# Gate and up of the paged experts from high and low parts, in three fp32r matmuls each

### Which function is being tuned?

```python
h = jnp.einsum('td,efd->etf', xt, fc1_w) + fc1_b[:, None, :]      # t 8192 tokens, d 128, f 256, e 15
xh, g = (h[..., :F], h[..., F:])                                  # F = 128
a = jax.nn.gelu(g, approximate=False) * xh * geglu_mult[:, None, :]
yexp = jnp.einsum('etf,edf->etd', a, fc2_w) + fc2_b[:, None, :]
y = jnp.einsum('etd,te->td', yexp, comb)                          # 3 weights of each token are not 0
```

### What was edited?

x and the gate and up weights of a page are split into a high part (rounded to fp32r) and a low part (the rest, also fp32r). ScalarE makes the high parts, VectorE the low part of x, GpSimd the low part of the weights. Each of gate and up is then high x high, high x low and low x high, summed in PSUM. The new tiles lie in space of other stages; some semaphores are merged.

```diff
-    xT = [mem.xcT, mem.o_sb]
+    xh = [mem.qk[:, 0, :], mem.kstage[:, 0:2, :].rearrange("p j t -> p (j t)")]
+    xl = [mem.qk[:, 1, :], mem.kstage[:, 2:4, :].rearrange("p j t -> p (j t)")]
+    high, low = (m[:, 0:2 * RING, :].rearrange("p (r i) f -> p r i f", i=2) for m in mem.wu)
 ...
     def tensor(pe, beside):
         def transpose_x(n):
             if n:
-                pe.wait_ge(xT_ready, n)
+                pe.wait_ge(x_lo, n)
 ...
+        def three(out, n, i):
+            hi, lo = high[:, n % RING, i, :], low[:, n % RING, i, :]
+            nc.tensor.matmul(out, hi, xh[n % 2], start=True, stop=False)
+            nc.tensor.matmul(out, hi, xl[n % 2], start=False, stop=False)
+            return nc.tensor.matmul(out, lo, xh[n % 2], start=False, stop=True)
+
         def gate(n):
-            pe.wait_ge(w_loaded[n % RING], 16 * (n // RING + 1))
-            pe.wait_ge(xT_ready, n + 1)
+            pe.wait_ge(w_ready, 2 * n + 1)
+            pe.wait_ge(x_lo, n + 1)
             if n >= 2:
                 pe.wait_ge(act_done, n - 1)
-            nc.tensor.matmul(gate_ps[n % 2], w[:, n % RING, 0:P], xT[n % 2][:], start=True, stop=True)\
-                .then_inc(gate_done, 1)
+            three(gate_ps[n % 2], n, 0).then_inc(gate_done, 1)
 
         def up(n):
 ...
-            nc.tensor.matmul(up_ps[n % 2], w[:, n % RING, P:2 * P], xT[n % 2][:], start=True, stop=True)\
-                .then_inc(up_done, 1)
+            three(up_ps[n % 2], n, 1).then_inc(up_done, 1)
 
         def down(n):
-            pe.wait_ge(w_scaled, n + 1)
+            pe.wait_ge(w_ready, 2 * n + 2)
 ...
     def scalar(act, beside):
-        def copy_xT(n):
-            act.wait_ge(xT_done, n + 1)
+        def high_x(n):
+            act.wait_ge(xT_done, n + 2)
             if n >= 2:
                 act.wait_ge(up_done, n - 1)
-            nc.scalar.copy(xT[n % 2][:], x_ps[:, :]).then_inc(xT_ready, 1)
+            nc.scalar.copy(xh[n % 2], x_ps[:, :]).then_inc(x_hi, 1)
+
+        def high_w(n):
+            act.wait_ge(w_loaded[n % RING], 16 * (n // RING + 1))
+            if n >= RING:
+                act.wait_ge(up_done, n - RING + 1)
+            nc.scalar.copy(high[:, n % RING].rearrange("p i f -> p (i f)"), w[:, n % RING, 0:2 * P]).then_inc(w_hi, 1)
 ...
         for n in range(PAGES):
             if n:
                 copy_y(n - 1)
             if n + 2 < PAGES:
-                copy_xT(n + 2)
+                high_x(n + 2)
             if n + 1 < PAGES:
                 activate(n + 1)
+            if n + 2 < PAGES:
+                high_w(n + 2)
 ...
     def vector(dve, beside):
+        def low_x(n):
+            dve.wait_ge(x_hi, n + 1)
+            if n >= 2:
+                dve.wait_ge(up_done, n - 1)
+            nc.vector.tensor_tensor(xl[n % 2], x_ps[:, :], xh[n % 2].bitcast(F32), ALU.subtract).then_inc(x_lo, 1)
 ...
         for n in range(PAGES):
+            if n + 2 < PAGES:
+                low_x(n + 2)
             if n:
                 copy_y(n - 1)
 ...
     def gpsimd(pool, beside):
         def load(n):
             if n >= RING:
                 pool.wait_ge(yT_ready, n - RING + 1)
                 pool.wait_ge(hidden, n - RING + 1)
+                pool.wait_ge(w_hi, n - RING + 1)
 ...
+        def low_w(n):
+            pool.wait_ge(w_loaded[n % RING], 16 * (n // RING + 1))
+            pool.wait_ge(w_hi, n + 1)
+            if n >= RING:
+                pool.wait_ge(up_done, n - RING + 1)
+            nc.gpsimd.tensor_tensor(low[:, n % RING].rearrange("p i f -> p (i f)"), w[:, n % RING, 0:2 * P],
+                                    high[:, n % RING].rearrange("p i f -> p (i f)").bitcast(F32), ALU.subtract)\
+                .then_inc(w_ready, 1)
+
         def scale(n):
-            pool.wait_ge(w_loaded[n % RING], 16 * (n // RING + 1))
             nc.gpsimd.tensor_scalar(w[:, n % RING, 2 * P:3 * P], w[:, n % RING, 2 * P:3 * P],
-                                    w[:, n % RING, WBIAS + 2:WBIAS + 3], None, ALU.mult).then_inc(w_scaled, 1)
+                                    w[:, n % RING, WBIAS + 2:WBIAS + 3], None, ALU.mult).then_inc(w_ready, 1)
 
         pool.wait_ge(chain, LISTED)
         for n in range(RING - 1):
             load(n)
         for n in range(PAGES):
+            low_w(n)
             scale(n)
             if n + RING - 1 < PAGES:
                 load(n + RING - 1)
```

More of the change, by code:

```diff
@@ L1963, in expert_pages @@
     RING = 4
-    tables, chain, turned, compact = (sem(n) for n in ("tables", "chain", "turned", "compact"))
+    tables, constants_in = sort_done["padded"]
+    constants_in += 16 * 3
+    chain, compact = sem("chain"), sem("compact")
     x_loaded, w_loaded, stored = ([sem(f"{n}{i}") for i in range(k)] for n, k in
                                   (("x_loaded", RING), ("w_loaded", RING), ("stored", 2)))
-    w_scaled, xT_done, xT_ready = sem("w_scaled"), sem("xT_done"), sem("xT_ready")
+    w_hi, w_ready, xT_done, x_hi, x_lo = (sem(n) for n in ("w_hi", "w_ready", "xT_done", "x_hi", "x_lo"))
     gate_done, up_done, act_done, hidden, down_done = (sem(n) for n in ("gate_done", "up_done", "act_done", "hidden", "down_done"))
@@ L1996, in load @@
             if n >= RING:
-                sp.wait_ge(xT_done, n - RING + 1)
+                sp.wait_ge(xT_done, n - RING + 2)
             row = sp.value_load(rows[1:2, n:n + 1], min_val=0, max_val=EXPERTS[0] * REGION - FN)
@@ L2008, in sync @@
         sp.dma_start(pidx[:], dram["pidx"]).then_inc(tables, 16)
-        sp.wait_ge(*sort_done["padded"])
+        sp.wait_ge(tables, constants_in)
         for s, v in sort_done["sorted"]:
@@ L2063, in tensor @@
         pe.wait_ge(chain, CHAIN)
-        nc.tensor.transpose(x_ps[0:32, 0:P], page[:], mem.ident[:]).then_inc(turned, 1)
+        nc.tensor.transpose(x_ps[0:32, 0:P], page[:], mem.ident[:]).then_inc(xT_done, 1)
         pe.wait_ge(chain, LISTED)
@@ L2101, in copy_y @@
                                  bias=w[:, n % RING, WBIAS + 3:WBIAS + 4]).then_inc(yT_ready, 1)
-        copy_xT(0)
-        copy_xT(1)
+        high_w(0)
+        high_w(1)
+        high_x(0)
+        high_x(1)
         activate(0)
@@ L2135, in page_table @@
             dve.wait_ge(*sort_done["placed"])
-            dve.wait_ge(tables, 16 * 3)
+            dve.wait_ge(tables, constants_in)
             nc.vector.memset(page[:], 0.0)
@@ L2163, in page_table @@
             nc.vector.tensor_tensor(page[:, 1:2], offset[:], inside[:], ALU.mult).then_inc(chain, 1)
-            dve.wait_ge(turned, 1)
+            dve.wait_ge(xT_done, 1)
             nc.vector.tensor_copy(rows[:], x_ps[0:32, 0:P]).then_inc(chain, 1)
@@ L2183, in vector @@
         page_table()
+        low_x(0)
+        low_x(1)
         multiply(0)
         for n in range(PAGES):
+            if n + 2 < PAGES:
+                low_x(n + 2)
             if n:
```

### What did one profiled run look like?

One profiled execution on the slowest core, in us unless ns is written; L12 is line 12 of the kernel. 1 busy time (PEld: TensorE's weight loads), 2 busy tenths in 40 slices (PEclk: granted clock), 3 DMA queues, 4 the chain that ended last, 5 costly groups with the idle time before them and its releaser, 6 DMA issues. The chain is left out here.

```text
span 1840.7 us, 42711 instructions
## 1 busy us (share of the span) xinstructions
PE 1593.3 (87%) x13077; PEld 1228.1 (67%) x13077; DVE 1278.1 (69%) x3581; ACT 1058.8 (58%) x1906; POOL 947.0 (51%) x1075
## 2 busy tenths in 40 slices
PE   7999999966666669999388888888769999999998
PEld 6889888843333335555277777777657777777776
DVE  3999999976555425544278777777768777777865
ACT  3777777743333235555266767676655656566564
POOL 4444444347777733333455555555315555565554
PEclk9999999997777779999589999999989999999999
DMA  3334333432222257777244444444420010110100
GB/s 82 95 92 101 101 94 94 120 131 83 83 79 75 83 158 211 209 211 210 88 106 121 120 110 128 105 125 115 121 84 18 18 35 18 34 34 17 34 12 24
DMA packets 173363, 173.80 MB, mean 94 GB/s; under 512 B 20912, under 2 KB 137264, under 8 KB 173008
## 3 DMA queue, kind: packets, MB, share of 16 engines
q1 hardware_dynamic: 157008, 135.10, 26.2%
q0 software_dynamic: 16256, 37.51, 7.8%
HBM read 85.24 MB, written 53.74 MB: 76 GB/s over the span
## 5 line engine op out<-in xcount | busy, mean ns | idle before, releaser
L1554 POOL TENSOR_TENSOR ff_hl<-probs,ff_hh 128x512 fp32r<-128x512 f32 x128 | 166.4, 1300 | 198.6 <-ACT ff_hh L1258 198.6
L1943 POOL DMA_INDIRECT sorted<-s_xn,s_posu x192 | 186.5, 971 | 64.5 <-issue 56.7
L878 POOL DMA_INDIRECT parts<-paged,slot_now x192 | 185.0, 964 | 54.0 <-issue 51.6
L416 PE MATMUL bank<-qk,wd 128*128 128x256 f32 x1024 | 192.7, 312 | 20.0 <-DVE qk L695 6.6
L570 ACT ACTIVATE probs<-probs 128x1024 f32<-128x1024 f32 x128 | 137.2, 1072 | 104.8 <-DVE probs L733 97.1
L442 PE MATMUL bank<-kst,qst 128*128 128x256 f32 x1024 | 164.2, 304 | 33.1 <-DVE probs L733 31.8
L416 PEld LDWEIGHTS bank<-qk,wd 128*128 128x128 f32 x1024 | 141.8, 195 | 49.7 <-ACT kstage L560 17.4
L442 PEld LDWEIGHTS bank<-kst,qst 128*128 128x128 f32 x1024 | 139.8, 194 | 45.2 <-DVE probs L733 26.6
L1252 ACT ACTIVATE probs<-bank 128x512 f32<-128x512 f32 x176 | 105.1, 597 | 89.6 <-PE bank L1124 85.8
L455 PE MATMUL bank<-ident,probs 128*128 128x128 f32 x1024 | 138.0, 279 | 14.4 <-ACT probs L570 13.7
L577 ACT COPY probsT<-bank 128x512 f32<-128x512 f32 x256 | 138.5, 597 | 8.6 <-PE bank L455 4.4
(11 more groups left out here) (261 smaller groups left out, 4434.3 us busy)
## 6 DMA issues: line engine op xcount, KB each, us to landing
kst<-kstage SPq DMA_DIRECT2D x256, 128.0 KB
p_x<-sorted SPq DMA_DIRECT2D x62, 256.0 KB, 2.7
paged<-p_y SPq DMA_DIRECT2D x62, 256.0 KB, 3.6
p_w<-in_wpage POOLq DMA_DIRECT2D x62, 194.0 KB, 3.5
ctx<-in_ctx SPq DMA_DIRECT2D x64, 128.0 KB, 2.5
x<-xnew SPq DMA_DIRECT2D x64, 128.0 KB
x<-in_x SPq DMA_DIRECT2D x32, 128.0 KB, 2.2
xres<-in_x SPq DMA_DIRECT2D x32, 128.0 KB
```

Of the source, the lines that this page charges most:

```text
L416: last = nc.tensor.matmul(out, mem.stack[:, i, part, 2 * (n % 2) + jj, :], mem.qk[:, part, i * AN:(i + 1) * AN], start=(part == 0), stop=( ...
L878: nc.gpsimd.indirect_dma_start(out=mem.parts[:, h.u, t, k, :], out_offset=None, in_=dram["paged"], in_offset=bass.IndirectOffsetOnAxis(ap= ...
L1554: nc.gpsimd.tensor_tensor(hl[b % LAG], hid[:, n], hh[b % LAG].bitcast(F32), ALU.subtract).then_inc(h_lo, 1)
L1943: nc.gpsimd.indirect_dma_start(out=dram["sorted"], in_=xn[:, g % RING, t, :], in_offset=None, out_offset=bass.IndirectOffsetOnAxis(ap=posu ...
```

### How long did it take before?

| what | before |
|---|---|
| time, median of 3 runs (lowest to highest) | 1842.97 us (1839.78 to 1844.9) |
| profiled execution: time, span | 1842.44 us, 1840.7 us |
| mean granted TensorE clock of the span | 0.939 |
| first and last weight load of the page stage issued | 653.1 us, 867.0 us |
| 560 to 640 us (sorting): TensorE busy, granted clock | 51.09 of 80 us, 0.73 |
| 700 to 760 us (pages): TensorE, VectorE, ScalarE, GpSimd busy, granted clock | 60.00, 33.48, 32.59, 20.32 of 60 us, 1.00 |
| 760 to 820 us (pages): the same | 60.00, 29.05, 31.46, 21.41 of 60 us, 1.00 |

### What was predicted before the run?

One serial loop per page was taken as the bound: 1.75 + 1.27 + 0.58 + 0.41 + 1.81 + 0.65, 6.5 us against 3.45; 58 pages add 175 us, 2018 us, or 2080 at clock 0.73. Forecast 2065 us, range 2005 to 2175.

### What happened to the run time?

The edit cost 13.2% of the run time.

| | before | after |
|---|---|---|
| time, median (lowest to highest), 4 runs each | 1843.93 us (1839.78 to 1846.96) | 2086.16 us (2084.41 to 2092.81) |
| ratio to before, 95% interval | | 1.1322 (1.1288 to 1.1356) |
| profiled execution: time, span | 1842.44 us, 1840.7 us | 2085.72 us, 2083.8 us |
| mean granted clock of the span | 0.939 | 0.897 |
| first start to last start of down's matmuls (62 pages) | 667.2 to 880.4 us | 664.4 to 1123.5 us |

The kernel became 13.2% slower, 242 us. The pages took 459.1 us in place of 213.2, which is 245.9 us more, so all of the loss lies in the page stage. First the page of after: the engines' busy time and part of the 40 slices.

A forecast was written before the change was run, and what follows sets the result against it.

The forecast's parts named there:

- The direction: Whole kernel: slower with chance 0.95, within 0.3% 0.01, faster 0.04.
- the cause: Page stage: low_w(n + 1) stands behind load(n + 3), which waits for copy_y(n - 1); each page becomes one serial loop.
- The loop's sum: Page stage: one page's serial steps add to 6.5 us at full clock, 7.5 us at clock 0.73.
- copy_y to load: Page loop: from copy_y's end to the load's issue, 1.27 us.
- load 0.60: Page loop: the load's issue on GpSimd, 0.58 us.
- low_w 0.74: Page loop: GpSimd's subtraction, about 0.65 us, half of the 1.30 us of a 128x512 subtraction.
- Waking TensorE: Page loop: waking TensorE takes up to 0.41 us.
- from down to the end of copy_y: Page loop: from down's start to the end of copy_y, 1.75 us.
- from gate to down: Page loop: gate to down on TensorE, 2.15 - 0.34 = 1.81 us.
- The clock: Page stage: at granted clock 0.73, TensorE's 2.9 us of work in the loop cost 1.1 us more, giving 2080 us.
- the saving on the other side: Page stage: if low_w ran ahead of the load's wait, 62 x 0.34 us saved would give about 1822 us.
- fit beside: Page stage: casts and the subtraction of x on ScalarE and VectorE fit beside TensorE's work; no size given.

### Why was the prediction right, but for the saving?

The direction and the cause came out as forecast, and the time within the range: 2065 us was predicted (2005 to 2175), 2086.16 measured, a ratio of 1.1322 to before.

**The main cause is a wait, made by the order of one engine's program.** low_w(n + 1), GpSimd's subtraction for the next page's weights, stands behind the load of weights for page n + 3; that load waits until ScalarE has added the bias of page n - 1 (copy_y), which waits for TensorE's down product of page n - 1; and the change makes TensorE's gate of page n + 1, which runs ahead of the next down, wait for low_w(n + 1). With the subtraction moved ahead of the load in GpSimd's program, and all else of the change kept, the kernel took 1842.06 us. With the loads moved to SyncE's program instead, 1845.12 us. With nothing of the change but the wait put into the kernel before (gate waits for what stands behind the load), 2079.84 us (one run) against 1843.63. The same work costs no more than the old in one order and 242 us more in the other.

GpSimd was busy for 13.45 of 60 us in the slowed stage, against 20.32 before: less busy, and yet the engine that held the others. An engine's busy share doesn't show that it is on the path; its place in a chain of waits does. The Trainium skill, page "TensorE: Matmul & The Clock Gate", section "Architectural detail: the array is 16× 32×32, not 1× 128×128", says that GpSimd's queue is strictly first in, first out in each of its cores. The trace agrees: low_w starts 0.02 us after the load's issue ends (825.79 + 0.58, 826.39), although its weights had landed at 812.12 and their high part was done at 821.34.

**The loop's sum** came out near the forecast, in part by luck. The prediction added up the steps of one page to 6.5 us at full clock, and to 7.5 at a clock of 0.73. The 58 pages whose load waits took 7.74 us in the mean (with the last three, 7.53), at a granted clock of 0.77 between 700 and 1100 us. The steps that the clock does not touch were close: copy_y to load 1.23 us in one page of after (forecast 1.27), load 0.60 (0.58), low_w 0.74 (0.65). Two others missed, to opposite sides. Waking TensorE took 0.05 us, not the 0.41 that served as a bound. And the two stretches with TensorE's work, from down to the end of copy_y and from gate to down, took 5.1 us in the mean, where 3.56 at full clock and 1.1 for the lower clock make 4.7. The prediction had TensorE idle for about half of the time; it was busy for 254.12 of those 400 us.

**The clock** was rightly expected to fall, but it fell in most pages and not in all. In one page TensorE had stood still for 2.92 us when gate began; the second and third product started 0.42 us apart (lower level, 1.2 GHz), and only within up did the spacing shrink towards the 0.23 of the upper level (2.4 GHz). From gate to down took 3.33 us there instead of the 1.81 forecast at full clock. In the next page TensorE had stood still for 2.91 us, and yet the spacing was 0.23, gate to down took 1.94 us and the whole page 6.30. So the stall ahead of gate does not decide the level by its length alone. The Trainium skill, page "TensorE: Matmul & The Clock Gate", section "What's actually happening", has the clock granted at two levels with the lower one after idleness. The spacings of 0.42 and 0.23 us agree with two levels. The clock is no cause of its own: it fell to 0.85 with float32 products and the wait alone, and stood at 1.00 with the fp32r products and the better order. But it adds to the price. An estimate from these pages: if all 58 had taken the 6.30 us of the upper level, the loop would have cost 58 x (6.30 - 3.45) = 165 us in place of 58 x (7.74 - 3.45) = 249.

**The step that failed is the saving on the other side.** The prediction held that, if low_w ran ahead of the load's wait, "TensorE would stay the bound, and 62 x 0.34 us saved would give about 1822 us". With low_w ahead the kernel took 1842.06 us. The TensorE term is nearly right: a page without a stall took 3.14 us there, against 3.45 before and 3.11 forecast. But the mean was 3.49, since gate there often came late. The kernel before needed a page's weights first in gate, and they had landed 1.5 us ahead of it (median of 45 pages); with the change the split must come between, and from the start of ScalarE's cast to gate that takes 1.32 us at the least, which uses up nearly all of that lead. ScalarE and GpSimd now wait for the landing (15.5 and 9.1 us in 160 us). That the casts "fit beside" was counted by busy time and left out when their input arrives. With a fifth buffer, which gives the landing one page more, these waits were gone and the kernel took 1835.92 us, which is a third of the 21 us forecast. Of what was still lost ahead of gate, 9.2 us over the pages, 9.0 fell where low_w starts right behind the load's issue, with its weights long landed: the order again, now over two pages. That is read from the trace; no run took it away by itself.

### What carries over to other kernels?

When a step joins an in-order engine's program, ask what its predecessors there wait for, and whether its new consumer comes earlier than the old one: a harmless place for scale became a serial loop for low_w, because gate needs it 5.6 us, more than a page and a half, earlier than down of the same page does. Count such a loop term by term, and price its TensorE part at the clock that the waiting stage is granted (0.77 here), not at that of the busy stage before (1.00). A step that reads prefetched data earlier also uses up the prefetch's lead; add that before counting a saving.

### What did the runs show of the hardware?

A float32 product of 512 columns took 0.86 us of TensorE before (761.73 to 762.59), three fp32r products 0.78 us in the page without a stall, with low_w moved ahead of the load (from up's start at 846.88 to down's at 847.66), so the split saves less than a tenth of each product. The page saved 0.31 us: 0.16 in its two products, and the rest ahead of them, where gate and up each started 0.36 us after the transposes' start in place of 0.44.

GpSimd's subtraction took 0.74 us at 128x256 and 1.30 at 128x512, so half the columns took more than half the time: 0.56 us for 256 columns, 0.18 besides. The Trainium skill, page "GPSIMD Engine Reference", section "Elementwise — side-by-side cycle accounting", gives about 2.6 cycles for an element with two inputs; an estimate from it, with the 1.2 GHz used there, is 256 x 2.6 / 1.2 GHz = 0.55 us, and the trace's 0.56 agrees.
